# When GpSimd normalises the rows of a coming segment in an eight-core attention kernel

## The edit

`head_norm(seg + G)` is called when the terms of tile 1 of a segment have been issued (after `selection_less` of tile 2), and no longer at the end of tile 3. It happens in 14 of the 16 segments (those with `seg + G < SEGS`), with the same instructions and waits.

```diff
                         if tile == 0:
                             for k in range(G, GROUPS):
                                 norm("head", k)
+                        if r == 1 and seg + G < SEGS:
+                            head_norm(seg + G)
                         if r == 0 and seg:
                             if has_ffn(seg - 1):
                                 norm("ffn", seg - 1)
...
                         if r == R - 1:
                             if seg and has_ffn(seg - 1) and seg - 1 + GROUPS < SEGS:
                                 norm("head", seg - 1 + GROUPS)
-                            if seg + G < SEGS:
-                                head_norm(seg + G)
```

## What the kernel has to compute

```python
x = t + ...                                     # 4 times 1024 tokens of 128 channels in the reference's attention view
for l in range(2):
    for j in range(2):
        i = l * 2 + j
        h = layernorm(x, ln_a_g[i], ln_a_b[i])  # (x - m) * rsqrt(v + eps) * g + b
        x = x + nsa(h, Wq[i], Wk[i], Wv[i], Wg[i], Wo[i])
        # nsa: mean blocks of 4 tokens, top block per token, own block, window of 2;
        #      three gated softmax attentions, 8 heads of 32
    h = layernorm(x, ln_f_g[l], ln_f_b[l])
    h = h @ W1[l] + b1[l]
    h = where(h > 0, h, 0.01 * h)
    x = x + h @ W2[l] + b2[l]
```

## Baseline

| | us |
|---|---|
| median of 3 runs | 1188.22 |
| lowest, highest | 1184.38, 1188.22 |
| the profiled execution | 1184.32 |
| its span on the slowest core (core 4) | 1182.4 |
| spans of the 8 cores | 1169.9 to 1182.4 |
| PE busy | 1061.7 (90%) |
| VectorE (DVE) busy | 919.3 (78%) |
| ScalarE (ACT) busy | 760.0 (64%) |
| GpSimd (POOL) busy | 684.7 (58%) |
| mean granted TensorE clock, core 4 | 0.968 |

### Its profile

One profiled execution on the slowest core, in us unless ns is written; L12 is line 12 of the kernel. 1 busy time (PEld: TensorE's weight loads), 2 busy tenths in 40 slices (PEclk: granted clock), 3 DMA queues, 4 the chain that ended last, 5 costly groups with the idle time before them and its releaser, 6 DMA issues.

```text
span 1182.4 us, 22864 instructions; the slowest of 8 cores (1169.9 to 1182.4 us)
## 1 busy us (share of the span) xinstructions
PE 1061.7 (90%) x7530; PEld 733.3 (62%) x7530; DVE 919.3 (78%) x1801; ACT 760.0 (64%) x2365; POOL 684.7 (58%) x1072
## 2 busy tenths in 40 slices
PE   2957889999999999989998999999999998987898
PEld 1625556666676667666665666667666765654566
DVE  2353198988897898788787898989889877888686
ACT  1312578777777777668775868677777776763243
POOL 1112176666757675777759576776667677664310
PEclk9978699999999999989999999999999999998899
DMA  4000000000000000000000000000000000002000
GB/s 123 1 18 19 10 1 9 2 10 4 8 2 9 9 21 4 8 4 7 2 10 1 29 2 10 1 10 1 10 6 6 2 9 2 9 1 72 1 19 19
DMA packets 8035, 14.53 MB, mean 12 GB/s; under 512 B 1208, under 2 KB 3968, under 8 KB 7792
## 3 DMA queue, kind: packets, MB, share of 16 engines
q1 hardware_dynamic: 7920, 13.08, 3.5%
HBM read 6.80 MB, written 2.10 MB: 8 GB/s over the span
## 4 chain that ended last, share of the span: by engine, by line
PE 43%; DVE 31%; POOL 7%; issue 5%; ACT 4%; DVEq 0%; POOLq 0%; ACTq 0%
PE ps L1292 7%; DVE o_tok L1810 6%; PE ps L1331 6%; DVE hot L1747 6%; PE ps L1360 6%; DVE kv_part L996 3%; PE ps L1240 2%; POOL own_prod L1480 2%; DVE prod L1755 2%; DVE lg L1761 2%; ACT e_tok L1104 2%; DVE neg_max L1738 2%; PE ps L1299 2%; PE ps L1453 2%; DVE lg L1817 2%
## 5 line engine op out<-in xcount | busy, mean ns | idle before, releaser
L1104 ACT ACTIVATE e_tok<-ps,neg_max 128x128 f32<-128x128 f32 (+1 forms) x384 | 156.6, 423 | 88.5 <-DVE neg_max L1738 88.0
L1331 PE MATMUL ps<-kv_part,hot 128*128 128x256 f32 x1152 | 188.2, 306 | 2.4 <-DVE prod L1755 2.4
L1331 PEld LDWEIGHTS ps<-kv_part,hot 128*128 128x128 f32 x1152 | 155.2, 190 | 20.8 <-issue 13.2
L1292 PE MATMUL ps<-k_mean,big_a 32*128 32x256 f32 (+1 forms) x1024 | 153.6, 376 | 1.5 <-ACT e_tok L1104 0.9
L969 POOL TENSOR_TENSOR terms<-v_sel,pt 128x512 f32<-128x512 f32 x126 | 147.1, 1231 | 4.9
L1747 DVE TENSOR_SCALAR hot<-e_blk,e_top 128x512 bf16<-128x512 f32 x192 | 143.1, 772 | 0.9 <-ACT e_blk L1041 0.9
L1810 DVE TENSOR_REDUCE o_tok<-terms 128x256 f32<-128x1792 f32 (+1 forms) x64 | 141.5, 2210 | 0.5 <-POOL terms L1516 0.4
L1738 DVE TENSOR_REDUCE neg_max<-ps 128x4 f32<-128x512 f32 (+1 forms) x96 | 90.4, 942 | 54.5 <-PE ps L1299 53.9
L1041 ACT ACTIVATE e_blk<-ps 128x512 f32<-128x512 f32 x192 | 116.8, 620 | 24.8 <-PE ps L1360 23.2
L1360 PE MATMUL ps<-const,e_tok 128*128 128x128 f32 x768 | 124.1, 285 | 0.7 <-DVE xa L1861 0.7
L1755 DVE TENSOR_TENSOR prod<-ps,qs 128x512 f32<-128x512 f32 x128 | 87.1, 680 | 42.6 <-ACT v_sel L1163 42.6
(11 more groups left out here) (241 smaller groups left out, 2298.3 us busy)
## 6 DMA issues: line engine op xcount, KB each, us to landing
kv_prev<-kv SPq DMA_DIRECT2D x16, 254.0 KB
w<-nsa_w SPq DMA_DIRECT2D x1, 1050.0 KB
w<-nsa_w SPq DMA_DIRECT2D x2, 525.0 KB, 3.6
kv<-x SPq DMA_DIRECT2D x2, 512.0 KB, 6.6
x_store<-v_sel SPq DMA_DIRECT2D x2, 512.0 KB, 2.6
own_prod<-moe_w SPq DMA_DIRECT2D x2, 512.0 KB, 5.1
qs<-x_store SPq DMA_DIRECT2D x2, 512.0 KB, 4.9
out<-kv SPq DMA_DIRECT2D x4, 256.0 KB, 2.1
```

The source lines that it names most:

```text
L1104: nc.scalar.activation(e_tok[:, s % 2, h, 0:n], score(s, h), ACT.Exp, bias=max_of(s)[:, h:h + 1], accum_out=sums[:, t, 0, a * HC + h:a * H ...
L1292: last = nc.tensor.matmul(score(u, h), qT[rows, a, t * P:(t + 1) * P], k_mean[rows, seg // G % 2, a, 0:n], start=pair == 0, stop=False)
L1331: last = nc.tensor.matmul(dst, one, kv_part[:, c, part, a * HC + h, :], start=(c == 0 and part == 0), stop=(c == g and part == PARTS - 1))
```

## Expected

PE was taken to bind the whole span at 90% busy. Gains of 5 and 7 us made 12 us; PE absorbing half and collisions of 2 us left 4 to 5 us: 1183.5 us, range 1175 to 1191.

## On the chip

New time over old: 1.0098, so slower.

| | before | after |
|---|---|---|
| median of 10 runs, us | 1184.68 | 1198.22 |
| the profiled execution, us | 1184.32 | 1201.23 |
| spans of its 8 cores, us | 1169.9 to 1182.4 | 1172.8 to 1199.4 |

The ratio after to before is 1.0098, with a 95% interval of 1.0080 to 1.0116: the kernel is 1% slower.

What follows compares the result with a forecast made beforehand.

Steps and rivals of the forecast that it cites:

- In the gap behind tile 1 the work costs nothing.: Behind tile 1's terms GpSimd idles 5.85 us, so the four hn_head operations, about 3.1 us, 14 times, should cost nothing there.
- VectorE's waits for the gates go, but PE's scores let only 1.7 us of 3.08 through, and 0.3 us of 1.65.: Behind halves 1, at the end of tile 3: two cases gain 1.7 us and five 0.3 us, 5 us together.
- Behind halves 0, kv_part's 2.63 us shrink and give 7 us.: Behind halves 0, own products on GpSimd run sooner and kv_part shortens: about 1 us in each of seven cases, 7 us.
- A collision of VectorE's operations with terms costs 0.3 us in 7 places.: VectorE's operations, no longer aligned to gate waits, may meet GpSimd's long terms operations: perhaps 0.3 us in 7 places, 2 us.
- The strongest way to the other side: GpSimd's terms hit VectorE's hot and kv_part: up to 1.4 us in 7 places, 1196 us; slower by over 0.5%: chance 0.12.

## Review

### Why the prediction was wrong

It forecast 1183.5 us, 4.7 us less than the 1188.2 that it started from, with 12% for slower. The kernel before took 1184.7 us, the changed one 1198.2 us, ratio 1.0098.

Main cause: taking four operations (3.1 to 3.7 us) away from the end of GpSimd's tile 3. With the same work put back there and also left at the new place the ratio is 1.0013; with it in neither place it is 1.0063 (intervals 0.9973 to 1.0054 and 1.0022 to 1.0104). What follows from the removal in the schedule is shown: GpSimd's next operations come sooner and run into VectorE's, hot takes 1.80 us for two and not 0.87, kv_part 2.06 us and not 1.22, and the segments together are 4.1 us longer. The ratio is 11.6 us of the slowest core. The other 7.5 us are not in the schedule. The mean core lost 3.3 us beyond the schedule (1177.2 us over 50 executions before, 1184.6 over 9 after), and the profile shows time at the low TensorE clock there; the rest is that the slowest core is hit harder than the mean. This part too goes with the removal: with the work in both places the mean core took 1177.2 us, with it in neither 1186.4. How the one leads to the other is not settled.

Point by point (each step of the prediction in short words, not its own):

- "In the gap behind tile 1 the work costs nothing." Right. GpSimd was still idle for 0.4 to 2.4 us behind it in 13 of 14 places (4.1 us in the first), and with the work in both places the segments were as long as before.
- "VectorE's waits for the gates go, but PE's scores let only 1.7 us of 3.08 through, and 0.3 us of 1.65." Right. The unit behind two of the halves 1 fell from 8.32 to 6.70 us, the others from 6.88 to 6.70: 4.1 us in all, where 5 were forecast. The total wait for gates went from 39.9 to 19.6 us, that for scores from 53.9 to 68.3 us.
- "Behind halves 0, kv_part's 2.63 us shrink and give 7 us." This step failed. kv_part did shrink, to 1.21 us. But the own product that had held it up now ran 3.7 us earlier and met two hot operations: 1.80 us and not 0.87. These PE waits for (1.19 us, before 0.26), and it doesn't wait for kv_part. Three segments got 1.4 us longer (61.0 to 62.4), 0.8 us of it in the unit of those two operations and 0.6 us in the last two units, where the cause was not followed; two segments stayed as they were; and only the two next to the feed-forward parts got 1.4 and 1.0 us shorter. In place of a gain of 7 us it was a loss of 2 us.
- "A collision of VectorE's operations with terms costs 0.3 us in 7 places." The term was mis-sized. kv_part took 2.06 us where it had taken 1.22, in all 7 segments behind halves 1, and the unit around it took 7.58 us and not 6.73: 0.85 us a place, 5.9 us where 2 were forecast.
- The strongest way to the other side named this collision, with up to 1.4 us in each of 7 places and 1196 us, and had too small a chance. Its mechanism was there; its time came close in part by luck, as the collisions and the gains net are 4.1 us and the rest is not of that kind. The 2.63 us that it leaned on were kv_part beside an own product and not beside terms.
- The low clock was not in the sum at all. With the move in the five segments ahead of those expected to gain, the schedule was 3.1 us shorter at full clock and the kernel still 0.4% slower: in the profile the mean core lost 13.3 us at low clock, 5.6 before.

The order of the instructions decides who waits. The Trainium skill ("SBUF — State Buffer", section "Who interferes with whom") says that a VectorE operation in a two-port mode contends with GpSimd, that one with two SBUF inputs contends with a GpSimd instruction that reads SBUF, and that the one issued first blocks the other for the whole instruction. The trace agrees where one reads single instructions. A hot operation that began 0.72 us behind an own product of 1.83 us took 1.40 us, undisturbed 0.48. kv_part, begun 0.32 us behind a terms operation, took 2.06 us, otherwise 1.22. The second operation on hn_head, begun 0.12 us behind a hot operation, took 1.34 us, otherwise 0.8, and hot took its 0.48. One row is not so plain: a 128x8 operation of GpSimd began 0.07 us behind a hot operation but 0.31 us ahead of kv_part, and ended only with kv_part (1.63 us, otherwise 0.31), while kv_part took its 1.22 us.

What stays open: why low clocks are more frequent. Between segments 0 and 1 they hit 27 of 40 cores in the profiles of five kernels with the move or the removal in five or more segments, and 2 of 16 in the two kernels without, although the stretch (160 to 180 us) ends ahead of the first removal that could act (194 us at the earliest), and two of the five kernels have nothing added in it either. With the move in one segment, 700 us later, they hit 4 of 8 and cost nothing in sum. With that stretch cured in both schedules the changed one took 1.0078 and the kernel before 0.9962, so the changed kernel loses time in other stretches too (segments 2 to 5 and 10 to 13). One profile of 8 cores for each kernel doesn't tell a rule from correlated chance there. The Trainium skill ("TensorE: Matmul & The Clock Gate", section "What's actually happening") says that the gate judges recent activity on a count of its own that does not start with the kernel, so that one kernel meets it differently from run to run. The trace fits this: in the profile of the kernel before, PE waited 1.26 and 0.85 us on two cores, up to 161.3 and 162.6 us on one and up to 161.7 and 162.9 us on the other. The first stayed at the upper level, the second fell to the lower one for 10.2 us right after.

### What to carry to other kernels

Work that seems to delay a critical engine may also keep a worse neighbour away from it: before moving an operation out of a full stretch, list what slides into its place and which operations of the other engine it then meets, above all those that PE waits for. Where two engines hold each other up, read single instructions: a merged row hides which began first. To find out whether a move's cost lies at the old or the new place, run both places and neither place. In an eight-core kernel compare segments at full clock and time at low clock separately, take the full-clock length only from cores with no low clock in the segment (59.5 us, seen on most cores here, was 58.0 at full clock), and compare the mean core over several executions: one profile showed 12.2 us where nine executions showed 7.4.

### What the runs showed of the hardware that was not expected

- Three GpSimd products of 128x256 in a row held two VectorE hot operations as long as one of 128x768 (1.86 and 1.80 us, undisturbed 0.87). Each hot operation was held by the product that had begun just ahead of it (1.00 and 0.95 us, undisturbed 0.48), so splitting the long operation gained nothing there.
- Two VectorE operations that follow each other can hold one GpSimd operation through both: the 128x8 operation beside a hot operation and kv_part took 1.63 us, otherwise 0.31.
- Filling 1.1 and 1.3 us of PE's waits with 9 matmuls kept the clock at full in the 20 us behind them on 16 of 16 cores in two kernels, and the kernel before with it took 0.9962 of its time (interval 0.9931 to 0.9994).
- The expert stage ran at a granted clock of 0.81 on two cores of the changed kernel, where the other six had 1.00. It is neither of the two levels nor a mixture of them: each 3 us from 1136 to 1154 us has 0.81. With short products two cores had it too (0.81 from 1130 to 1170 us). No run ties it to the change. Core 4 after:

```profile
1130.00:1170.00 40.00, 40.00 (x201) 29.63 (x200) 29.52 (x135) 14.11 (x21) 4.11 (x7) 0.79 0.04 14
1145.00:1148.00 3.00, 3.00 (x18) 2.40 (x18) 1.66 (x9) 0.78 (x2) 0.00 (x0) 0.81 0.00 0
```
